# Fewer dummy products and another order of work at the start of an attention stage

**Profiler page.** The page is one execution under the profiler, slowest core; times in us unless marked ns, Lnnn a source line. Parts: engine busy times, 40 slices in busy tenths (PEclk is TensorE's granted clock), DMA queues, the critical chain, the costliest instruction groups (busy, mean ns, idle before and its releaser), DMA issues.

```text
span 123.6 us, 2223 instructions; the slowest of 8 cores (121.7 to 123.6 us)
## 1 busy us (share of the span) xinstructions
PE 116.5 (94%) x748; PEld 99.7 (81%) x748; DVE 102.6 (83%) x229; ACT 64.8 (52%) x192; POOL 65.0 (53%) x73
## 2 busy tenths in 40 slices
PE   6886999999799999999999999999999999999990
PEld 6783458787577888889988999999999999999860
DVE  1799559699998687998998879999999999999032
ACT  4010358998868796878833656444444144451000
POOL 3304684889899836995890543333333747530000
PEclk9999999999999999999999999999999999999999
DMA  4789787079999399999930000555455500000004
GB/s 86 162 273 322 263 164 202 11 244 217 284 359 350 81 296 355 288 329 293 346 154 0 0 0 5 170 172 170 170 175 168 171 0 0 0 0 5 0 2 168
DMA packets 6295, 19.94 MB, mean 161 GB/s; under 512 B 747, under 2 KB 1515, under 8 KB 5867
## 3 DMA queue, kind: packets, MB, share of 16 engines
q1 hardware_dynamic: 4972, 15.79, 40.6%
q0 software_dynamic: 1024, 3.80, 10.9%
q10 hardware_dynamic: 288, 0.22, 0.6%
HBM read 19.28 MB, written 0.52 MB: 160 GB/s over the span
## 4 chain that ended last, share of the span: by engine, by line
PE 73%; DVE 8%; DMA 7%; POOL 4%; ACT 3%; issue 1%; SPq 1%; DVEq 0%; POOLq 0%
PE bank L986 46%; PE bank L1130 8%; DMA wq_raw<-wq 7%; PE bank L1112 5%; PE bank L1013 5%; PE bank L1100 4%; POOL rstd L368 2%; PE bank L1196 2%; PE bank L1003 2%; DVE xgTL L743 1%; POOL km L375 1%; DVE kvrow L816 1%; DVE wkvL L738 1%; ACT L546 1%; DVE kkL L856 1%
## 5 line engine op out<-in xcount | busy, mean ns | idle before, releaser
L456 POOL TENSOR_TENSOR low<-full,high 128x512 fp32r<-128x512 f32 x16 | 21.3, 1336 | 27.8 <-ACT high L588 27.8
L588 ACT ACTIVATE high<-full 128x512 fp32r<-128x512 f32 x32 | 19.6, 632 | 22.4 <-DVE full L921 22.4
L926 DVE TENSOR_TENSOR low<-full,high 128x512 fp32r<-128x512 f32 x16 | 23.9, 1496 | 0.0
L986 PE MATMUL bank<-x1H,high 128*128 128x256 f32 x64 | 18.3, 286 | 0.0
L986 PE MATMUL bank<-x1L,high 128*128 128x256 f32 x64 | 18.0, 282 | 0.0
L986 PE MATMUL bank<-x1H,low 128*128 128x256 f32 x64 | 18.0, 281 | 0.0
L921 DVE SCALAR_TENSOR_TENSOR full<-int,s_up 128x512 f32<-128x512 int32 x16 | 15.8, 987 | 0.0
L986 PE MATMUL bank<-high,x2L 128*128 128x512 f32 x32 | 12.6, 395 | 0.0
L986 PE MATMUL bank<-low,x2H 128*128 128x512 f32 x32 | 12.6, 395 | 0.0
L986 PE MATMUL bank<-high,x2H 128*128 128x512 f32 x32 | 12.6, 395 | 0.0
L986 PEld LDWEIGHTS bank<-x1H,low 128*128 128x128 f32 x64 | 12.1, 190 | 0.6
(11 more groups left out here) (172 smaller groups left out, 274.8 us busy)
## 6 DMA issues: line engine op xcount, KB each, us to landing
int<-w_steps SPq DMA_DIRECT2D x16, 512.0 KB, 9.9
wkv_raw<-wkv SPq DMA_DIRECT2D x2, 512.0 KB, 11.1
s_up<-s_up_in SPq DMA_DIRECT2D x1, 1024.0 KB, 9.8
upB<-up_b POOLq DMA_DIRECT2D x1, 1024.0 KB, 7.3
wo_raw<-wo SPq DMA_DIRECT2D x1, 1024.0 KB, 7.6
dnA<-dn_a POOLq DMA_DIRECT2D x1, 768.0 KB, 9.2
xT_raw<-xT SPq DMA_DIRECT2D x2, 256.0 KB, 7.6
wq_raw<-wq SPq DMA_DIRECT2D x2, 256.0 KB, 8.6
```

Of the source, the lines that this page charges most:

```text
L456: nc.gpsimd.tensor_tensor(low_w, full_w, high_w.bitcast(F32), ALU.subtract).then_inc(low_up, 1)
L588: nc.scalar.activation(half_of(slots[j % SLOTS][HIGH], half), half_of(slots[j % SLOTS][FULL], half), ACT.Copy).then_inc(high, 1)
L926: nc.vector.tensor_tensor(low_w, full_w, high_w.bitcast(F32), ALU.subtract).then_inc(low_dn, 1)
L986: mm = nc.tensor.matmul(dst, w, m, start=(first and i == 0), stop=(last and i == len(pairs) - 1))
```

**Timings so far.**

| what | value |
|---|---|
| time, median of 3 runs | 125.86 us (125.53 to 126.67) |
| the profiled execution's own time | 125.39 us |
| its span, slowest core | 123.6 us (cores 121.7 to 123.6) |
| TensorE busy | 116.5 us, 94% of the span |
| VectorE busy | 102.6 us, 83% |
| ScalarE busy | 64.8 us, 52% |
| GpSimd busy | 65.0 us, 53% |
| granted TensorE clock | 0.996 to 1.0 |

**Computes.**

```python
q, k = _rope(_rms(q, q_norm_scale), pos), _rope(_rms(k, k_norm_scale), pos)
k_blocks = k_blocks.at[blk, :, off, :].set(k.transpose(0, 2, 1, 3))
v_blocks = v_blocks.at[blk, :, off, :].set(v.transpose(0, 2, 1, 3))
...
scores = jnp.einsum('bghtd,bgsd->bghts', qg, k_all) * SCALE
allowed = (kpos[None, None, :] <= pos[:, :, None]) & (kpos[None, None, :] > pos[:, :, None] - WINDOW)
p = jax.nn.softmax(jnp.where(allowed[:, None, None, :, :], scores, -jnp.inf), axis=-1)
o = jnp.einsum('bghts,bgsd->bghtd', p, v_all)
...
y1 = x1 @ w_up + b_up + x1 @ w_up_lora_a @ w_up_lora_b
y2 = relu(y1) @ w_down + b_down + relu(y1) @ w_down_lora_a @ w_down_lora_b
return x + y2
```

**Change tried.**

- Scores of the first two pairs follow each other. Of the dummies, 7 calls after the first scores and 6 before the last keys' transposes become 2 after the second scores and 1 after the first transposes.
- The last keys' transposes move from the second pair to the third, the second queries' transposes from the end of the third pair to the middle of the fourth. What ScalarE and VectorE do with them moves along, and the copies of old values are two rounds later.
- GpSimd makes the fourth keys' sine product and factor ahead of the second queries' products, and the second queries' factor ahead of issuing four loads.
- The masks' positions (a shift and a clamp at zero) are computed by VectorE ahead of the first cosines, not by ScalarE; the masks' load is issued once the second token tile has been gathered, not after all gathers.

```diff
+            sp.wait_ge(xg_in[1], 16)
+            sp.dma_start(steep[:], masks_in).then_inc(masks_dma, 16)
             for t in range(KT):
                 sp.wait_ge(xg_in[t], 16)
             sp.wait_ge(old_in, 16 * TT)
-            sp.dma_start(steep[:], masks_in).then_inc(masks_dma, 16)
...
             mask_of(0)
+            key_sines(KT - 1)
+            key_factor(3, 5)
             query_product(qm1, "C", 1, qm1_pool)
             query_product(qm2[1], "S", 1, qm2_pool)
-            key_sines(KT - 1)
-            key_factor(3, 5)
...
             mask_of(1)
+            query_factor(1, 6)
             for dst, src, done in ((upB, up_b, upB_high), (upA, up_a, upA_high), (dnA, dn_a, dnA_high), (dnB, dn_b, dnB_high)):
                 nc.gpsimd.dma_start(dst[:], src).then_inc(done, 16)
-            query_factor(1, 6)
...
-            positions_before()
...
+                if i == LAST_KEYS + 3:
+                    query_high(1)
                 if i < HEADS:
                     exp(i)
-                if i == LAST_KEYS:
+                if i == LAST_KEYS + 1:
                     key_high(KT - 1)
-                if i == LAST_KEYS + 1:
-                    query_high(1)
...
+            dve.wait_ge(masks_dma, 16)
+            dve.wait_ge(kv_neg_ready, 1)
+            nc.vector.tensor_scalar(steep[:, KQ * P:], steep[:, KQ * P:], kv_neg[:, 0:1], 0.0, ALU.add, ALU.max).then_inc(before_ready, 1)
             cosines(1)
...
-                if i < TT:
-                    keep_old_values(i)
-                if i == LAST_KEYS - 2:
+                if i == 1:
                     key_cosines(KT - 1)
+                if i in (2, 3):
+                    keep_old_values(i - 2)
+                if i == LAST_KEYS:
                     rotate_keys(KT - 1)
-                if i == LAST_KEYS - 1:
+                if i == LAST_KEYS + 1:
                     scale_keys(KT - 1)
-                if i == LAST_KEYS + 1:
+                if i == LAST_KEYS + 2:
                     key_low(KT - 1, slice(0, G // 2))
-                if i == LAST_KEYS + 2:
+                if i == LAST_KEYS + 3:
                     query_low(1)
...
-            for pair in range(PAIRS + 2):
-                if pair < PAIRS:
+            scores(0)
+            scores(1)
+            keep_busy(pt_bank[1], 2)
+            for pair in range(1, PAIRS + 2):
+                if 2 <= pair < PAIRS:
                     scores(pair)
-                if pair == 0:
-                    keep_busy(pt_bank[1], 7)
                 for e in range(2):
                     if 1 <= pair <= PAIRS:
                         transpose_p(2 * (pair - 1) + e)
+                    if pair == 1 and e == 0:
+                        keep_busy(pt_bank[1], 1)
                     if pair >= 2:
                         values(2 * (pair - 2) + e)
+                    if pair == LAST_QUERIES + 1 and e == 0:
+                        transpose_queries(1)
                 if pair == LAST_QUERIES:
-                    transpose_queries(1)
-                if 2 * pair + 1 == LAST_KEYS:
-                    pe.wait_ge(k_sums, G * KQ)
-                    pe.wait_ge(row_out, KQ)
-                    keep_busy(o_bank[0], 6)
                     transpose_keys(KT - 1)
```

More of the change, by code:

```diff
@@ L526, in query_high @@
                 nc.scalar.activation(qs[0][:, :, t * P:t * P + P], qT_bank[t][:].rearrange("p (c t) -> p c t", c=KD), ACT.Copy).then_inc(qh, 1)
[L529 to L532, removed]
             token_high(0)
```

**Predicted.** TensorE was taken to bound the stretch from 33.5 to about 45.8 us. Removing 2.6 us of dummies brings the fifth scores 2.1 us earlier; less 0.3 us for a slow load and handovers, 1.8 us: 124.1 us, range 123.1 to 125.4.

**Effect.** New time over old: 1.0205, so slower.

The kernel became slower. The changed kernel takes 128.24 us (median of 4 runs, 127.44 to 128.74), the kernel before, beside it, 126.09 us (125.53 to 126.67): a ratio of 1.0205, with a 95% interval of 1.0153 to 1.0256. Some executions of any kernel are some per cent slower, often with a lower granted clock on one die; medians here count them, ratios and percentages leave them out.

What follows compares the result with a forecast made beforehand.

Steps and rivals of the forecast that it cites:

- the one on the loads: LoRA factor loads: issued some 3 us later, low parts end near 58 to 60 us, first low weights near 64.
- the forecast start of 41.5 and length of 1.67: GpSimd's last factor, 1.67 us at 45.48 us, was to move up to about 41.5 us.
- the slack of some 2 us: Before the first up products: low weights ready near 64 us, first up products near 66 us, so slack remains.
- A slow load could take part of the gain: LoRA loads ahead of the low weights: 0.3 us taken off for a slow load and for handovers together.
- The gain on TensorE: From first scores to about 45.8 us: 20 dummy records go, 2.6 us; 1.8 us in all reaches the end.
- the fifth pair of scores: Started at 45.84 us; hanging on the second queries' low part, it was to be ready near 43.7, 2.1 us earlier.
- both blocks of dummies: Between first scores and about 45.8 us: 14 and 12 records, 1.89 and 1.56 us, claimed to lie on the chain.
- The masks: Their positions fall into VectorE's idle 0.78 us before the cosines, if the masks have landed, and cost nothing.
- The clock: Without dummies TensorE pauses; 1.2 GHz for some 4 us of work costs 4 us, about 128 us; slower overall 0.06.

**Why the prediction was wrong.**

The prediction was 124.1 us, faster by 1.4%. Measured were 128.24 us beside 126.09 us, slower by 2.05% (interval 1.5% to 2.6%).

**The main cause of the slowdown** is that the four LoRA loads (`upB`, 1 MB, is the first) were moved behind GpSimd's factor of the second queries. The output weights wait for that same factor. So both went out together: `upB` at 45.90 us and the output weights at 46.03 on the slowest core, with 3 MB of weight steps behind, where before the LoRA loads had a lead of 6.9 us. The 1 MB load then took 12.6 to 14.1 us on half of the cores, not 6.0 to 8.1. GpSimd makes its low parts (what is left of a number when its high part is taken off) in a fixed order behind that load: 6.3 us for `upB`, then `upA`, `dnA` and the weights. The first low weight was done at about 69.7 us while TensorE wanted it at 67.9, and TensorE waited 2.7 to 3.9 us in all on those cores. Putting the loads back ahead of the factor and nothing else gave 125.04 us beside 125.36 (ratio 0.9969). Making that one move in the kernel before gave 129.02 and 130.27 us in its two comparable runs, beside the same 125.36. Leaving the loads late but holding the weights back until `upB` had landed gave 125.36 us, with no wait for low weights. On the slowest core late masks (below) came on top. The other three of these cores waited for the masks 0.9 us at most, and their spans still were 125.0 to 125.7 us, where they had been 122.0 to 122.6.

**The step that failed** was the one on the loads: issued some 3 us later, low parts done near 58 to 60 us, first low weights near 64 us, slack left. It left the output weights' traffic beside the load out. An end at 58 to 60 us means that the low parts of `upB` begin at 52 to 54; on the slowest core they began at 58.99, 5 to 7 us later. Of that, 2.7 us is the factor, which ended at 45.9 us where the forecast start of 41.5 and length of 1.67 put it near 43.2 (1.7 us of it the late first scores), and the other 2.3 to 4.3 us is the load. The first low weight came near 69.7. TensorE was ready for it at 67.9 us (forecast: near 66), so the slack of some 2 us that was said to remain was a wait of 1.9 us. "A slow load could take part of the gain" was priced within 0.3 us. Putting the loads back took the ratio from 1.0205 to 0.9969, which is some 3.0 us. This should have been the strongest rival, because one wait of SyncE's, for the factor being moved, set when the competing loads leave.

**The gain on TensorE** was of the right kind and somewhat too large. The prediction had the fifth pair of scores 2.1 us earlier, and 1.8 us in all. Counted from the first scores, it came after 10.5 us (35.20 to 45.66) and not 12.3 (33.50 to 45.77), 1.8 us less, on all eight cores alike; TensorE stood still for 0.5 us ahead of it. On three of the cores whose LoRA load was on time the whole 1.8 us was still there at the first up products (32.31 in place of 34.1 us). The time shows less. With loads and masks put back, the rest of the change gave 124.48 us beside 125.36, 0.9% faster (0.5 to 1.3%), and no kernel that was run gained 1.8 us. In that kernel the four loads stand ahead of the factor again, and TensorE waits 0.5 us for a copy of VectorE on the slowest core, so what the order of work is worth with all else well placed stays open.

One reading behind this gain was wrong. The prediction put both blocks of dummies on the chain of waits. The chain of the kernel before holds only the second; from 33.5 to 37.5 us, where the first block lies, it runs over VectorE and ScalarE:

```profile
33.65 0.68 DVE kkL L856 x3
...
36.78 0.72 ACT sm L571 x2
...
37.54 0.55 PE bank L1112 x3
38.09 1.39 PE bank L1003 x12
```

So the 2.6 us of dummies could not be counted as a gain as they stood. The forecast for the fifth pair, got by following the orders of the engines, came near all the same; no run took out one block alone.

**The masks** were said to cost nothing if they had landed. They had on three cores, and on four VectorE waited 0.2 to 0.9 us. On the slowest they landed 6.92 us after their issue (4.6 before), VectorE waited 1.29 us ahead of the cosines, and the first scores came 1.7 us late. The condition was named, but not priced. With the loads put back, putting the masks' part back as well took the time from 125.04 to 124.48 us, so it is worth about 0.6 us (0.2 to 1.1); the traces of those two runs do not show where.

**The clock**, named as the strongest way to a slower kernel, did not move where the dummies were taken out: with 3 dummy calls in place of 13 the granted clock is 1.00, the 2.4 GHz level, on all eight cores from 33 to 66 us. In the profiled execution it fell on one core, 4, and later: TensorE stood for 2.7 us waiting for low weights until 68.43 us, and the granted clock was 0.50, the 1.2 GHz level, from 69 to 71 us and back at 1.00 from 72 us. Two other cores waited as long or longer (2.7 and 3.4 us) and kept 1.00. So this followed the late load on one core, and core 4 was not the slowest.

That loads of different engines get in each other's way is what the Trainium skill, page "DMA: Bandwidth & Descriptors", section "Issuing engines are not separate DMA queues", says: DMAs of ScalarE, SyncE and GpSimd end up on the same 16 DMA engines and interleave. The traces here agree: the same 1 MB took 7.3 us with a lead of 6.9 us, and 12.6 us without.

**What to carry to other kernels.**

When an instruction moves, look for every queue that waits on its semaphore: here one factor released both the output weights and, by its new place, the loads that had to be ahead of them. A landing time from a profile holds only for the traffic beside it; if two transfers come to start together, price the one with the longer chain of work behind it at both sizes. And look at all cores: spans of 121 and 126 us in the same execution point at something shared between them or at a race, which one core's page would not show.

**What the runs showed of the hardware.**

**Cores in pairs.** Of each pair of cores (0 and 1, 2 and 3, 4 and 5, 6 and 7) one is 3.8 to 5.0 us longer than the other in the profiled execution of the changed kernel, and 0.9 to 4.9 us in its other three runs; in the profiled execution of the kernel before it is 1.9 us at most. Core 1 was the late one in all four runs; in the other pairs it was now one core, now the other. In 8 us of the changed kernel, from 46 us on core 0 and from 48 us on core 1, core 0 moved 359 GB/s and core 1 287. The Trainium skill, page "HBM Reference", section "Specifications (TRN2)", says that the two cores of a domain share its bandwidth, about 358 GB/s each. Core 0 had that share and core 1 did not, so the split was not even here. No run had one core of a pair silent, so the sharing itself is not shown, nor what decides which core loses.

**VectorE beside GpSimd.** The same 128x512 operation on the masks took 0.48 us on core 0 and 0.95 us on core 1, where GpSimd had begun an operation of 0.72 us at 24.19 us, just before VectorE's at 24.25. The cosines behind it took 0.95 in place of 0.42 us, beside a GpSimd product from 25.06. Not every operation of GpSimd does this: on core 0 the 0.48 us (from 22.80) fell within a GpSimd factor on 128x8 numbers that ran from 22.45 to 24.12 us. The Trainium skill, page "SBUF — State Buffer", section "Who interferes with whom", describes a port pair that the two engines share, which some operations of VectorE need and where the later engine is blocked until the other's instruction is done. The two doubled durations agree with that. The 0.48 us beside the factor do not fit a block until the factor's end. It was not tested by itself.
